# Attention-weighted 3x3 convolution: patches of 64 columns at all nine taps, and four moves in the prologue

## What was changed

The normalised rows `xn` get a zero column on both sides (66 columns a row, the two outer ones cleared once in the prologue). All nine taps then take 64 columns: the patches `u`, `uh`, `ul` are always 1024 elements wide, `uh` and `ul` keep the order row, half, column, so that the matmul reads rows of 64 with a gap of 64 between them, and it writes whole rows of 64 in the sum. ScalarE's cast and VectorE's subtraction run over flat arrays. The windows and the centres read 64 of the 66 columns of a row.

In the prologue: ScalarE's cast of the first pair's third window comes behind the hidden layer and the tap bias; VectorE's low part of it comes behind the row split of the taps; ScalarE casts one tap of the output weights ahead of the steps rather than two; GpSimd's first piece of a low window waits for the third normalisation rather than for the first product `u`; the centre casts for the second pair come at step 7 (counted from 0) rather than 3.

```diff
--- before.py
+++ after.py
@@ -58,7 +58,7 @@
 
 FIRST_ORDER = (2, 3, 0, 1)
 
-W_FIRST = 2
+W_FIRST = 1
 
 LATE = 2
 
@@ -68,6 +68,8 @@
 STATS = {2: 4, 3: 1, 4: 1, 5: 1, 6: 1, 7: 1, 8: 1, 9: 6}
 CHAN_AT, DEV_AT, EPS_AT, ROOT_AT = 10, 16, 1, 2
 X_HIGH_AT, X_LOW_AT = 3, 9
+
+X_HIGH_FIRST_AT = 7
 ROWS_HIGH_AT = ((6, 9, 9, 15), (6, 9, 12, 17), (7, 11, 11, 16), (6, 10, 10, 15))
 WINDOWS = (0, 3, 1, 2)
 M12_AT, HIDDEN_D_AT, TAP_BIAS_AT, HIDDEN_C_AT = 9, 11, 12, 12
@@ -93,6 +95,7 @@
     N = BR * COLS
     PAIRS = R // (2 * BR)
     PR = 2 * BR
+    SC = COLS + 2
     HR = R // 2 + 1
     ROW = H * COLS
     FLAT = BR * ROW
@@ -118,7 +121,7 @@
 
         xraw = sb("xraw", [P, H, R * COLS])
 
-        xn = sb("xn", [P, 2, HR, H, COLS])
+        xn = sb("xn", [P, 2, HR, H, SC])
         xt = sb("xt", [P, XT_SLOTS, FLAT])
         xth = sb("xth", [P, 2, WIN, BR, H, COLS], F16)
         xtl = sb("xtl", [P, 2, WIN, BR, H, COLS], F16)
@@ -321,30 +324,6 @@
         def flat(a):
             return a.rearrange("p r h c -> p (r h c)")
 
-        def cells(l):
-
-            dx = ORDER[l % TAPS] % 3
-            return slice(1 if dx == 0 else 0, COLS - 1 if dx == 2 else COLS)
-
-        def width(l):
-            return cells(l).stop - cells(l).start
-
-        def patches(a, slot, l):
-
-            return a[:, slot].rearrange("p r h c -> p (r h c)")[:, 0:H * BR * width(l)]
-
-        def by_half(a):
-            return a.rearrange("p (h r c) -> p h r c", h=H, r=BR)
-
-        def gated(l):
-
-            return u[:, l % 2, 0:H * BR * width(l)].rearrange("p (r h c) -> p h r c", h=H, r=BR)
-
-        def patch_rows(a, part, l, h, rows):
-
-            w = width(l)
-            return patches(a, l % 4, l)[part, (h * BR + rows.start) * w:(h * BR + rows.stop) * w]
-
         def conv_cells(kx):
 
             first, last = (1 if kx == 0 else 0), (COLS - 1 if kx == 2 else COLS)
@@ -410,6 +389,10 @@
 
             sp.wait_ge(stored, 16 * B * PAIRS + 16 + ST0)
 
+        def window_rows(q, r, part):
+
+            return rows_of(q, r)[:, part.start // ROW:part.stop // ROW, :, 1:1 + COLS].rearrange("p r h c -> p (r h) c")
+
         def window_of(p, c):
 
             if p == 1:
@@ -421,8 +404,8 @@
             q = p % PAIRS
             first, second, op = ((0, 2, ALU.subtract), (1, 2, ALU.add), (2, 1, ALU.subtract),
                                  (3, 1, ALU.subtract))[WINDOWS[c]]
-            return eng.tensor_tensor(window_of(p, c)[:, part], flat(rows_of(q, first))[:, part],
-                                     flat(rows_of(q, second))[:, part], op)
+            return eng.tensor_tensor(window_of(p, c)[:, part], window_rows(q, first, part),
+                                     window_rows(q, second, part), op)
 
         def row_window_low(eng, p, c, part):
             w = WINDOWS[c]
@@ -438,7 +421,7 @@
 
         def inside(q, b):
 
-            return rows_of(q, 1 + b).rearrange("p r h c -> p (r h) c")
+            return rows_of(q, 1 + b)[:, :, :, 1:1 + COLS].rearrange("p r h c -> p (r h) c")
 
         def centre(a, b):
             return a[:, b].rearrange("p r h c -> p (r h) c")
@@ -448,9 +431,12 @@
         def _(pool):
             nc.gpsimd.memset(ghalf[:], -0.5)
             nc.gpsimd.memset(ones, 1.0)
-            nc.gpsimd.memset(xn[:, 0, 0], 0.0)
+            nc.gpsimd.memset(xn[:, 0, 0, :, 1:1 + COLS], 0.0)
             nc.gpsimd.memset(x0h[:, 0, 0], 0.0)
-            nc.gpsimd.memset(xn[:, 1, HR - 1], 0.0).then_inc(zeroed, 1)
+            nc.gpsimd.memset(xn[:, 1, HR - 1, :, 1:1 + COLS], 0.0)
+            for col in (0, SC - 1):
+                ins = nc.gpsimd.memset(xn[:, :, :, :, col:col + 1], 0.0)
+            ins.then_inc(zeroed, 1)
 
             pool.wait_ge(w_loaded[0], 16)
             nc.gpsimd.tensor_tensor(g02, g[:, 0], g[:, 2], ALU.add).then_inc(combined, 1)
@@ -552,7 +538,7 @@
                 pool.wait_ge(xth_done, WIN + n + 1)
                 for m, part in enumerate(PARTS):
                     if n == 0 and m == 0:
-                        pool.wait_ge(u_done, U0 + 1)
+                        pool.wait_ge(xn_done, 3)
                     else:
                         pool.wait_ge(lo_done, 2 * n + m + LO0)
                     ins = row_window_low(nc.gpsimd, 1, c, part)
@@ -607,7 +593,7 @@
                 act.wait_ge(u_done, g + 1 + U0)
 
                 act.wait_ge(used, g - 3 + USED0)
-                nc.scalar.activation(by_half(patches(uh, l % 4, l)), gated(l), ACT.Copy).then_inc(hi_done, 1)
+                nc.scalar.activation(flat(uh[:, l % 4]), u[:, l % 2], ACT.Copy).then_inc(hi_done, 1)
 
             def rows_high(p, q, c):
                 act.wait_ge(xt_done, WIN * p + c + 1 if p > 1 else WIN + FIRST_ORDER.index(c) + 1)
@@ -673,11 +659,11 @@
                                      scale=rstd[:, h:h + 1]).then_inc(xth_done, WIN // H)
             rows_high(1, 1, 2)
             rows_high(1, 1, 3)
-            rows_high(1, 1, 0)
             act.wait_ge(wd_low, 2)
             hidden_d(0)
             hidden_c(0)
             tap_bias(0)
+            rows_high(1, 1, 0)
             rows_high(1, 1, 1)
             act.wait_ge(wscale_done, 2)
             act.wait_ge(w_loaded[2], 2 * 16)
@@ -699,7 +685,7 @@
                         if e == ROWS_HIGH_AT[q][c] + (LATE if p == 0 else 0):
                             rows_high(p + 2, (q + 2) % PAIRS, c)
                 if not (last and q == PAIRS - 1):
-                    if e == X_HIGH_AT:
+                    if e == (X_HIGH_FIRST_AT if p == 0 else X_HIGH_AT):
                         x_high(p + 1, (q + 1) % PAIRS, 0)
                         x_high(p + 1, (q + 1) % PAIRS, 1)
                     if e == M12_AT:
@@ -846,12 +832,12 @@
                     if p == 0 and h == 1:
                         ins.then_inc(xn_halves, 1)
                     ins = nc.vector.tensor_scalar(
-                        xn[:, :, q * BR + 1:q * BR + 1 + n, h],
+                        xn[:, :, q * BR + 1:q * BR + 1 + n, h, 1:1 + COLS],
                         xraw[:, h, first * COLS:(first + 2 * n) * COLS].rearrange("p (r a c) -> p a r c", a=2, c=COLS),
                         gmean[:, h:h + 1], rstd[:, h:h + 1], ALU.subtract, ALU.mult)
                     if single is not None:
                         ins = nc.vector.tensor_scalar(
-                            xn[:, (single + 1) % 2, (single + 1) // 2, h],
+                            xn[:, (single + 1) % 2, (single + 1) // 2, h, 1:1 + COLS],
                             xraw[:, h, single * COLS:(single + 1) * COLS],
                             gmean[:, h:h + 1], rstd[:, h:h + 1], ALU.subtract, ALU.mult)
                 ins.then_inc(xn_halves if p == 0 else xn_done, 1)
@@ -895,17 +881,15 @@
                 dve.wait_ge(hi_done, g - 1 + HI0)
                 dve.wait_ge(lo_done, g - 1 + LO0)
                 dve.wait_ge(t_done, 2 * g + 2)
-
-                c = cells(l)
                 nc.vector.scalar_tensor_tensor(
-                    out=u[:, l % 2, 0:H * BR * width(l)].rearrange("p (r c) -> p r c", r=BR * H),
-                    in0=t[:, :, :, c].rearrange("p r h c -> p (r h) c"), scalar=1.0,
-                    in1=rows_of(q, b + dy)[:, :, :, c.start + dx - 1:c.stop + dx - 1].rearrange("p r h c -> p (r h) c"),
+                    out=u[:, l % 2].rearrange("p (r c) -> p r c", c=COLS),
+                    in0=t[:].rearrange("p r h c -> p (r h) c"), scalar=1.0,
+                    in1=rows_of(q, b + dy)[:, :, :, dx:dx + COLS].rearrange("p r h c -> p (r h) c"),
                     op0=ALU.add, op1=ALU.mult).then_inc(u_done, 1)
 
             def low(g, l):
                 dve.wait_ge(hi_done, g + 1 + HI0)
-                nc.vector.tensor_tensor(by_half(patches(ul, l % 4, l)), gated(l), by_half(patches(uh, l % 4, l)),
+                nc.vector.tensor_tensor(flat(ul[:, l % 4]), u[:, l % 2], flat(uh[:, l % 4]),
                                         ALU.subtract).then_inc(lo_done, 1)
 
             def drain(p, b, last=False):
@@ -963,7 +947,7 @@
             for h in range(H):
                 dve.wait_ge(xn_halves, h + 1)
                 dve.wait_ge(xth_done, WIN // H * (h + 1))
-                nc.vector.tensor_tensor(x0l[:, :, :, h], xn[:, :, 0:BR + 1, h], x0h[:, :, :, h],
+                nc.vector.tensor_tensor(x0l[:, :, :, h], xn[:, :, 0:BR + 1, h, 1:1 + COLS], x0h[:, :, :, h],
                                         ALU.subtract).then_inc(xtl_done, WIN // H)
             dve.sem_inc(xn_done, 1)
             dve.wait_ge(wd_high, 3)
@@ -976,9 +960,6 @@
             dve.wait_ge(xt_done, WIN + 2)
             for c in (0, 1):
                 row_window(nc.vector, 1, c, WHOLE).then_inc(xt_done, 1)
-            dve.wait_ge(xt_done, WIN + 3)
-            dve.wait_ge(xth_done, WIN + 3)
-            row_window_low(nc.vector, 1, 0, WHOLE).then_inc(xtl_done, 1)
             yd_rest(0)
             dve.wait_ge(wred_done, 2)
             weight_scale(4, 1)
@@ -986,6 +967,9 @@
```

(11 more changed lines are left out.)

## What the kernel has to compute

```python
yc = relu(einsum('bnhw,mn->bmhw', x, w_c1) + b_c1)          # m = 64
c = einsum('bmhw,nm->bnhw', yc, w_c2) + b_c2
yd = relu(conv3x3(x, w_d1, b_d1))
d = einsum('bmhw,km->bkhw', yd, w_d2) + b_d2                # k = 9
patches = extract_patches(x)                                # zero padding of 1
attn = 1.0 + tanh(d[:, None, :, :, :] + c[:, :, None, :, :])
out = einsum('bnkhw,onk->bohw', patches * attn, W)
# around it: x + conv(group_norm(x)), 32 groups
```

## Where the time went without the edit

| | before |
|---|---|
| median of 3 runs | 2082.46 us (2082.27 to 2083.18) |
| time of the profiled execution | 2082.19 us |
| its span in the trace | 2080.4 us |
| TensorE busy | 2045.4 us (98%) |
| VectorE busy | 1780.5 us (86%) |
| ScalarE busy | 1589.6 us (76%) |
| GpSimd busy | 728.1 us (35%) |

### Profiler output for the unedited kernel

How to read it: one execution, slowest core, us unless ns; L and a number is a source line. 1 busy time by engine, 2 the same in 40 slices (tenths; PEclk the granted TensorE clock), 3 DMA queues, 4 the chain that set the end, 5 groups by cost and what they waited for, 6 DMA issues and landing times.

```text
span 2080.4 us, 44832 instructions
## 1 busy us (share of the span) xinstructions
PE 2045.4 (98%) x18262; PEld 877.6 (42%) x18262; DVE 1780.5 (86%) x1853; ACT 1589.6 (76%) x2163; POOL 728.1 (35%) x571
## 2 busy tenths in 40 slices
PE   5999999999999999999999999999999999999999
PEld 2444444444444444444444444444444444444444
DVE  8998888888889888898888987899888998887787
ACT  4877787778787777877787777877777877777776
POOL 3433333333333333433333333433333333333200
PEclk9999999999999999999999999999999999999999
DMA  4211103111021111211113011130111300111101
GB/s 161 107 42 47 47 6 127 42 47 46 27 107 47 41 47 47 87 46 42 46 47 111 23 45 44 47 128 6 46 42 48 126 27 27 46 42 47 47 6 62
DMA packets 33036, 115.83 MB, mean 56 GB/s; under 512 B 3008, under 2 KB 3648, under 8 KB 32576
## 3 DMA queue, kind: packets, MB, share of 16 engines
q1 hardware_dynamic: 32400, 112.83, 15.2%
q10 hardware_dynamic: 432, 0.14, 0.0%
HBM read 71.01 MB, written 33.55 MB: 50 GB/s over the span
## 4 chain that ended last, share of the span: by engine, by line
PE 88%; ACT 6%; DVE 3%; issue 3%; DMA 0%; ACTq 0%; POOL 0%; SPq 0%; DVEq 0%
PE acc L1126 65%; PE yp L1150 12%; PE sc L1079 6%; ACT t L603 2%; PE sc L1075 2%; PE yp L1126 1%; ACT uh L610 1%; PE yp L1199 1%; ACT xth L614 1%; PE yp L1209 1%; DVE u L900 1%; ACT yd L629 1%; ACT wstage L629 1%; PE acc L1098 0%; DVE bnst L802 0%
## 5 line engine op out<-in xcount | busy, mean ns | idle before, releaser
L603 ACT ACTIVATE t<-sc,vec 128x512 f32<-128x512 f32 x1152 | 715.5, 662 | 415.9 <-PE sc L1079 352.6
L900 DVE SCALAR_TENSOR_TENSOR u<-t,xn 128x1008 f32<-128x1008 f32 (+1 forms) x576 | 697.4, 1211 | 262.8 <-ACT t L603 261.3
L1126 PE MATMUL acc<-uh,wh 64*128 64x504 f16 (+3 forms) x4504 | 866.3, 379 | 0.6
L1126 PE MATMUL acc<-ul,wh 64*128 64x504 f16 (+3 forms) x4504 | 859.5, 376 | 0.0
L1126 PE MATMUL acc<-uh,wl 64*128 64x504 f16 (+3 forms) x4504 | 859.5, 376 | 0.0
L908 DVE TENSOR_TENSOR ul<-u,uh 128x1008 f16<-128x1008 f32 (+1 forms) x576 | 694.6, 1206 | 7.4 <-ACT uh L610 7.3
L610 ACT ACTIVATE uh<-u 128x1008 f16<-128x1008 f32 (+1 forms) x576 | 609.0, 1057 | 0.4 <-DVE u L900 0.4
L424 POOL TENSOR_TENSOR xt<-xn 128x512 f32<-128x512 f32 (+1 forms) x242 | 333.0, 1376 | 568.4 <-DVE ul L908 530.2
L429 POOL TENSOR_TENSOR xtl<-xt,xth 128x512 f16<-128x512 f32 x244 | 309.4, 1268 | 515.3 <-DVE ul L908 498.0
L1126 PEld LDWEIGHTS acc<-uh,wh 64*128 64x128 f16 x4504 | 223.1, 95 | 400.1 <-PE acc L1126 154.6
L1126 PEld LDWEIGHTS acc<-uh,wl 64*128 64x128 f16 x4504 | 225.0, 95 | 260.9
(11 more groups left out here) (152 smaller groups left out, 1014.7 us busy)
## 6 DMA issues: line engine op xcount, KB each, us to landing
xraw<-in_x_dram SPq DMA_DIRECT2D x32, 1024.0 KB, 8.7
osb<-in_x_dram SPq DMA_DIRECT2D x32, 1024.0 KB, 5.0
out_dram<-osb SPq DMA_DIRECT2D x31, 1024.0 KB, 4.0
yc<-yc SPq DMA_DIRECT2D x64, 128.0 KB, 2.4
wstage<-in_w_out_dram SPq DMA_DIRECT2D x1, 1280.0 KB, 14.6
osb<-in_w_out_dram SPq DMA_DIRECT2D x1, 1024.0 KB, 16.5
out_dram<-osb SPq DMA_DIRECT2D x2, 512.0 KB, 2.8
uh<-in_w_d_dram SPq DMA_DIRECT2D x1, 576.0 KB, 3.9
```

The costliest lines, as they stand in the source:

```text
L603: nc.scalar.activation(t[:, :, h, :], sc[:, h, :].rearrange("p (r c) -> p r c", c=COLS), ACT.Tanh, bias=vec[:, 2 + h:3 + h]).then_inc(t_do ...
L900: nc.vector.scalar_tensor_tensor(out=u[:, l % 2, 0:H * BR * width(l)].rearrange("p (r c) -> p r c", r=BR * H), in0=t[:, :, :, c].rearrange ...
L1126: ins = nc.tensor.matmul(sum_of(n)[:, m, :].rearrange("p (r c) -> p r c", c=COLS)[:, rows, cells(l)], w[part, k, h, m * P:(m + 1) * P], pa ...
```

## On the chip

New time over old: 0.9962, so close to no change.

| | before | changed |
|---|---|---|
| median | 2082.72 us (2082.27 to 2083.22, 6 runs) | 2074.56 us (2074.16 to 2076.23, 6 runs) |
| ratio | | 0.9962, 95% interval 0.9950 to 0.9973 |
| span in the trace | 2080.4 us | 2072.7 us |
| VectorE busy | 1780.5 us | 1792.5 us |
| ScalarE busy | 1589.6 us | 1592.4 us |

A forecast was written before the change was run, and what follows sets the result against it. The prediction took TensorE to bound the kernel, busy 499.57 of 500 us in a steady stretch. From 2082.5 us it took 9 us for the side taps' pairs and 1 us for the prologue, forecasting 2072.5 us, range 2062 to 2084.

The forecast's parts named there:

- 504 columns in runs of 63 cost as much as 512, and 2 ns more: Side taps' output matmul pairs on TensorE: runs of 63 cost what the eight omitted columns save, plus 2 ns.
- reading rows of 64 with a gap costs nothing: Output matmuls' new read layout: no cost expected, as channel matmuls reading so start 0.21 to 0.22 us apart.
- The sum: Whole kernel: 2082.5 us less 9 us for the pairs and 1 us for the prologue, giving 2072.5 us.
- 4608 times 2 ns, -9 us: Side taps' output pairs on TensorE: 4608 pairs each 2 ns cheaper, -9 us.
- The prologue's -1 us: Prologue chain to first scores: ScalarE's cast (about 1 us) and VectorE's low part (about 1.2 us) leave it; -1 us counted.
- VectorE's extra work stays hidden: u and ul at side taps: 20 ns more each, 15 us in all, hidden since VectorE is busy 432 of 500 us.
- The strongest way to the slower side: Side taps' pairs paced by columns: 8 more cost 3.3 ns, times 4608 +15 us, 2097 us; slower by over 0.2%: 0.11.

## Afterwards

### Why the prediction was right, and where its terms were off

**The main cause.** The gain, 2082.72 to 2074.56 us, comes from the shape of the operands of TensorE's output matmuls at the six side taps, those that reach left or right of the cell. These matmuls run in pairs, two of 64 contraction rows side by side. Before, each read one run of 504 packed patch columns and wrote them as 8 runs of 63 with a gap of one; such a pair started every 217.9 ns. Now it reads 8 runs of 64 with a gap and writes 512 columns whole, every 215.85 ns, with 8 more columns. With nothing altered in the changed kernel but those two operands, put back to the old shapes, it took 2083.30 us against 2083.37 us for the kernel before: the whole gain is gone, with VectorE, ScalarE, GpSimd and the prologue left as changed.

**"504 columns in runs of 63 cost as much as 512, and 2 ns more" held.** The step was that the packed runs of 63 cost what the eight omitted columns save, and 2 ns more. Averaged over thousands of pairs it is 217.9 against 215.9 ns. That the 2 ns was met so closely is partly luck: it was read from a few groups of six pairs (1.30 to 1.33 us against 1.29 to 1.31 us) whose starts are printed to 0.01 us, which is 1.7 ns a pair, and it is a mean of two unlike kinds. At the left taps, which write columns 1 to 63 of a row, a pair started every 219.2 ns; at the right taps, which write columns 0 to 62, every 216.7 ns. Matmul by matmul from the second pair of blocks on, the left taps save 6.75 us and the right taps 0.91 us. The Trainium skill, in TensorE: Matmul & The Clock Gate, section "Wait — 56ns, not 53.3ns?", gives for back-to-back matmuls of N columns a distance of N / 2.4 GHz plus about 2.5 ns and measures 215.7 ns at 512 columns. The traces agree at 512 columns (215.9 ns) and, with one run of 504 read and one written, at 504 (212.5 ns). The packed read with gapped write lies 5.4 ns above that, 6.7 ns at the left and 4.2 ns at the right taps.

**What makes the 5.4 ns.** The side taps' operands were tried in four ways at 504 columns, in an otherwise changed kernel:

| read | written | pair starts every | left, right taps | kernel | ratio to the kernel before, same chip |
|---|---|---|---|---|---|
| one run of 504 | one run of 504 | 212.5 ns | 212.5, 212.5 ns | 2064.1 us | 0.9909 |
| one run of 504 | 8 runs of 63, gap of 1 | 217.9 ns | 219.2, 216.7 ns | 2083.3 us | 1.0000 |
| 8 runs of 63, gap between | one run of 504 | 215.9 ns | 215.8, 215.8 ns | 2075.8 us | 0.9965 |
| 8 runs of 63, gap between | 8 runs of 63, gap of 1 | 216.3 ns | 215.8, 216.7 ns | 2077.2 us | 0.9970 |
| 8 runs of 64, gap of 64 | 512 whole (the change) | 215.85 ns | 215.8, 215.8 ns | 2074.6 and 2075.7 us | 0.9962 and 0.9965 |

The gapped write costs 5.4 ns when the read is one run, but 0.4 ns when the read is broken at the same places: there it costs 0.8 ns at the right taps and nothing at the left ones, where it had cost most. The Trainium skill, in PSUM — Partial Sum Buffer, section "Specifications (TRN2)", says that any non-contiguous access pattern there slows matmuls significantly. The first two rows of the table agree (19 us of kernel time for the write alone), the last two of 504 columns hardly show it. Why the two costs do not add up, and why the left taps differ from the right ones, is open. The prediction named the runs of 63, which is right, but did not say whether the read or the write was to blame.

**That reading rows of 64 with a gap costs nothing held.** The ground given was that the matmuls of the channel part already read so and start 0.21 to 0.22 us apart. The 512-column pair starts every 215.9 ns with a read in one run (before) and every 215.85 ns with a read in rows of 64 (now).

**The sum was a little too large: -10 us forecast, -8.2 us measured.** For the pairs the prediction had 4608 times 2 ns, -9 us. From the scores of the second pair of blocks to the last outputs, the traces show -7.1 us: -7.66 us in the side taps and +0.55 us elsewhere, most of it (+0.41 us) in the centre taps. Before that stretch, where 114 of the 4608 pairs run, one trace of the changed kernel gained 0.7 us and the other 0.1 us. In the stretch itself (a step's outputs are two turns of six pairs) the pairs inside a turn gained their 2 ns, 3.3 ns at the left and 0.8 ns at the right taps, but the first pair right behind the scores gained 1.4 ns at the left taps and lost 0.9 ns at the right ones. Waits that a faster TensorE meets are part of what was given back: its score loads wait 44 times for the tanh instead of 18 times, 18.3 instead of 15.5 us.

**The prologue's -1 us was not there to be measured.** This term of the sum missed. With only the prologue's moves put into the kernel before, it took 2082.71 against 2083.37 us, ratio 0.9998 with an interval from 0.9988 to 1.0007. Two traces of the same changed kernel differ there by 0.6 us, as much as the changed kernel's first trace gained on the kernel before. The reason that the prediction gave for so small a gain, that VectorE must do the moved work later anyway, was not tested by itself, and an effect of some tenths of a us was not told apart from zero.

**That VectorE's extra work stays hidden held.** The prediction priced it at 15 us; VectorE's busy time rose by 12.0 us (1780.5 to 1792.5) while the span fell by 7.7 us.

**The strongest way to the slower side did not come.** It priced the pairs by their columns, 3.3 ns for 8 more, and ended at 2097 us. Its rule is true of operands in one run: 212.5 ns at 504 and 215.9 ns at 512 columns are 3.4 ns apart. It did not hold here because the kernel before never got the 212.5 ns for its 504 columns.

### What to carry to other kernels

In this kernel, leaving out border columns shortened a matmul only where both its operands stayed in one run (212.5 ns); with rows of 63 written into rows of 64, the eight omitted columns were paid for and 2 ns more, 3.3 ns more where the row starts at column 1 and 0.8 ns where it starts at column 0. Price such a form by the distance of starts, averaged over many instructions, not by its column count, and change the read and the write one at a time before naming the culprit. Split such a mean by tap before explaining it. Here TensorE is busy 98% of the span, and 2 ns in each of 4608 pairs was worth more than all moves in the prologue.

### What the runs showed of the hardware that was not expected

- At 504 columns, one run read and 8 runs of 63 written start every 217.9 ns, but 8 runs of 63 read and written only every 216.3 ns: breaking the read too made the pair 1.6 ns faster and the kernel 6.1 us (2083.3 to 2077.2 us). All of it is at the left taps (219.2 to 215.8 ns); the right taps stay at 216.7 ns.
- 8 runs of 63 read with a flat write take 215.9 ns, the same as 8 runs of 64 (215.85 ns), though 8 columns fewer are streamed; one run of 504 takes 212.5 ns. Runs of 63 are not all alike: written from column 1 they took 219.2 ns and from column 0 216.7 ns, with the same read in one run. Other lengths than 63 and 64 were not tried.
